# Row maxima of layer 1's attention: one reduction for both heads of a pair instead of one for each head

**Profiler page.** The page is one execution under the profiler, slowest core; times in us unless marked ns, Lnnn a source line. Parts: engine busy times, 40 slices in busy tenths (PEclk is TensorE's granted clock), DMA queues, the critical chain, the costliest instruction groups (busy, mean ns, idle before and its releaser), DMA issues. The chain is left out here.

```text
span 1749.9 us, 23211 instructions
## 1 busy us (share of the span) xinstructions
PE 1463.4 (84%) x7796; PEld 718.3 (41%) x7796; DVE 1015.4 (58%) x1630; ACT 784.7 (45%) x1112; POOL 527.1 (30%) x530
## 2 busy tenths in 40 slices
PE   5987879888749899995578788887799997998988
PEld 1334324334224466663243434443344443444443
DVE  4756766657447789988563645453524346345354
ACT  2824725526327988885132332322222442432453
POOL 1410703505217722220589996000302003011000
PEclk8998998988879999998688998998898998998999
DMA  7990020000005511113331100010300010010000
GB/s 249 281 62 1 24 87 6 18 0 16 10 9 178 175 62 49 56 41 105 102 88 34 40 17 25 17 27 1 116 1 1 1 60 0 0 60 0 0 13 12
DMA packets 81012, 89.40 MB, mean 51 GB/s; under 512 B 32022, under 2 KB 66470, under 8 KB 79398
## 3 DMA queue, kind: packets, MB, share of 16 engines
q1 hardware_dynamic: 72534, 71.18, 15.9%
q0 software_dynamic: 5328, 15.62, 2.7%
q10 hardware_dynamic: 3072, 1.58, 0.4%
HBM read 52.80 MB, written 29.18 MB: 47 GB/s over the span
## 5 line engine op out<-in xcount | busy, mean ns | idle before, releaser
L1889 ACT ACTIVATE l_prob<-ps 128x1280 f32<-128x1280 f32 x64 | 79.2, 1237 | 161.1 <-PE ps L1774 161.1
L1400 DVE TENSOR_SCALAR_CACHE_REDUCE below<-mag_w,trial 128x2048 bf16<-128x2048 f32 x62 | 145.3, 2343 | 1.6 <-DVE trial L1392 0.2
L1323 ACT ACTIVATE rows<-mag_w,trial 128x2048 bf16<-128x2048 f32 x62 | 124.3, 2005 | 33.9 <-DVE trial L1392 31.6
L1967 DVE TENSOR_REDUCE l_mx<-ps 128x1 f32<-128x128 f32 (+3 forms) x256 | 108.7, 482 | 50.8 <-PE ps L1752 50.8
L2514 DVE SCALAR_TENSOR_TENSOR c_h_lo<-ps,c_h_hi 128x512 f16<-128x512 f32 x96 | 65.3, 688 | 125.3 <-ACT c_h_hi L2412 125.2
L2412 ACT ACTIVATE c_h_hi<-ps 128x512 f16<-128x512 f32 x96 | 57.0, 596 | 173.3 <-PE ps L2249 173.3
L2247 PE MATMUL ps<-c_h_hi,net_hi 128*128 128x512 f16 x256 | 102.1, 399 | 31.7 <-DVE c_h_lo L2514 26.2
L878 POOL TENSOR_TENSOR prob<-prob,causal 128x256 f32<-128x256 f32 x64 | 52.1, 814 | 225.4 <-DVE prob L722 223.9
L2672 POOL TENSOR_TENSOR type_hi<-type_stage,zero 128x4096 f16<-128x4096 f32 x4 | 28.1, 7036 | 291.5 <-DMA type_stage<-in_type_wo 242.5
L2248 PE MATMUL ps<-c_h_lo,net_hi 128*128 128x512 f16 x256 | 101.6, 397 | 0.0
L2249 PE MATMUL ps<-c_h_hi,net_lo 128*128 128x512 f16 x256 | 101.2, 395 | 0.0
(11 more groups left out here) (433 smaller groups left out, 3861.6 us busy)
## 6 DMA issues: line engine op xcount, KB each, us to landing
slots<-rows SPq DMA_DIRECT2D x1, 17280.0 KB, 67.7
w_first<-in_experts SPq DMA_DIRECT2D x48, 256.0 KB, 3.5
x_row<-slots SPq DMA_DIRECT2D x39, 128.5 KB
w_hi<-routed_out SPq DMA_DIRECT2D x8, 512.0 KB, 7.4
type_stage<-in_type_wi SPq DMA_DIRECT2D x4, 1024.0 KB, 4.8
type_stage<-in_type_wo SPq DMA_DIRECT2D x4, 1024.0 KB, 6.8
prob<-in_l_up SPq DMA_DIRECT2D x1, 2304.0 KB, 8.3
mag_w<-in_f_w SPq DMA_DIRECT2D x2, 1024.0 KB
```

The costliest lines, as they stand in the source:

```text
L1323: act.activation(marks, mag[2][:, :], ACT.Sign, bias=trial[:, 2 + i:3 + i].bitcast(F32), scale=-1.0, accum_out=count[:, 2 + i:3 + i]).then ...
L1400: dve.tensor_scalar(below[:, :], values[:, :], limit, 0.0, ALU.is_lt, ALU.add, accum_out=into).then_inc(counted, 1)
L1889: act.activation(prob[:, h % SLOTS, :], sc_ps[:, 0:SCW], ACT.Exp, scale=HD ** -0.5).then_inc(exp_done, 1)
L1967: dve.tensor_reduce(mx[:, p % 2, qt, a:a + 1], ps[:, tile % 4, 0:qt * P + P], AX, ALU.max).then_inc(row_max, 1)
```

**Old kernel.**

| what | value |
|---|---|
| median of 3 runs | 1758.98 us (1753.38 to 1760.79) |
| profiled execution, own time | 1751.66 us |
| its span | 1749.9 us |
| busy in the span | PE 1463.4 us (84%), DVE 1015.4 us (58%), ACT 784.7 us (45%), POOL 527.1 us (30%) |
| layer 1 attention | about 875 to 1215 us of the span |
| PE busy in 1061 to 1115 us (the heads of one batch) | 40.59 of 54.00 us, granted clock 0.97 |
| PE busy in 874 to 925 us (the heads of the first batch) | 39.79 of 51.00 us, granted clock 0.89 |
| DVE L1967 (row maxima), whole kernel | 256 instructions, 108.7 us, mean 482 ns; 50.8 us idle before them, ended by PE L1752 |

**Task.**

```python
def _L1_attn_ref(x, Wq, bq, Wk, bk, Wv, bv, Wo, bo):
    B, S, D = x.shape
    H, Hd = (N_HEADS, HEAD_DIM)          # 16, 16
    q = (x @ Wq + bq).reshape(B, S, H, Hd).transpose(0, 2, 1, 3)
    k = (x @ Wk + bk).reshape(B, S, H, Hd).transpose(0, 2, 1, 3)
    v = (x @ Wv + bv).reshape(B, S, H, Hd).transpose(0, 2, 1, 3)
    scores = jnp.einsum('bhsd,bhtd->bhst', q, k) / jnp.sqrt(jnp.float32(Hd))
    causal = jnp.tril(jnp.ones((S, S), dtype=bool))
    scores = jnp.where(causal, scores, jnp.float32(-jnp.inf))
    attn = jax.nn.softmax(scores, axis=-1)
    out = jnp.einsum('bhst,bhtd->bhsd', attn, v)
    out = out.transpose(0, 2, 1, 3).reshape(B, S, D)
    return out @ Wo + bo
```

**Change tried.** The tiles of row scores are laid out anew. A tile now holds one query tile of both heads of the pair, side by side: 2 x 128 and 2 x 256 columns in one bank each, 2 x 384 and 2 x 512 columns over two banks. Which banks these are alternates with the pair. One `tensor_reduce` with two outputs replaces two with one output each, so a pair has 4 of them and not 8. TensorE does the same matmuls in another order and signals once a tile, after both heads. Of pair p + 1 the query tiles 0 and 1 come before the first scores of pair p, tile 2 after these and before the weighing, tile 3 after it.

```diff
+    def row_tile(p, qt):
+
+        n = qt * P + P
+        if qt < 2:
+            return ps[:, 2 * (p % 2) + qt, 0:2 * n].rearrange("p (a n) -> p a n", a=2)
+        first = 2 * ((p + 1) % 2) if qt == 2 else 2 * (p % 2)
+        return ps[:, first:first + 2, 0:n]
...
-        def row_scores(b, p, a, half):
-
-            if a == half == 0:
+        def row_scores(b, p, qt):
+
+            if qt == 0:
                 pe.wait_ge(stack_in[p % STACKS], (b * (PAIRS // STACKS) + p // STACKS + 1) * 16 * STACK_DMAS)
                 pe.wait_ge(second_in[p % STACKS], (b * (PAIRS // STACKS) + p // STACKS + 1) * 16 * SECOND_DMAS)
                 if p == 0:
                     pe.wait_ge(qk_lo_done, (b + 1) * 2 * DC)
-            for qt in range(2 * half, 2 * half + 2):
-                tile = 2 * NT * p + NT * a + qt
-                n = qt * P + P
-                if tile >= 4:
-                    pe.wait_ge(row_max, b * 2 * NT * PAIRS + tile - 3)
-                o = ps[:, tile % 4, :]
-                pe.matmul(o[:, 0:n], q_st[:, p % STACKS, qt * P:qt * P + P], k_st[:, p % STACKS, a, 0:n], start=True, stop=False)
-                pe.matmul(o[:, n - P:n], identb[:, :], later_key[:, :], start=False, stop=True).then_inc(pe_row, 1)
+            if qt == 3 or p >= 1:
+                pe.wait_ge(row_max, b * NT * PAIRS + NT * p + (0, 0, 0, 2)[qt])
+            n = qt * P + P
+            for a in range(2):
+                o = row_tile(p, qt)[:, a, :]
+                pe.matmul(o, q_st[:, p % STACKS, qt * P:qt * P + P], k_st[:, p % STACKS, a, 0:n], start=True, stop=False)
+                mm = pe.matmul(o[:, n - P:n], identb[:, :], later_key[:, :], start=False, stop=True)
+            mm.then_inc(pe_row, 1)
...
-            for a in range(2):
-                row_scores(b, 0, a, 0)
-                row_scores(b, 0, a, 1)
+            for qt in range(NT):
+                row_scores(b, 0, qt)
             for p in range(PAIRS):
                 ahead = p + 1 < PAIRS
                 shift(b, p)
                 if ahead:
-                    row_scores(b, p + 1, 0, 0)
+                    row_scores(b, p + 1, 0)
+                    row_scores(b, p + 1, 1)
                 scores(b, 2 * p)
                 if ahead:
-                    row_scores(b, p + 1, 0, 1)
+                    row_scores(b, p + 1, 2)
                 if p >= 2 and p % 2 == 0:
                     weigh(b, p // 2 - 1, p)
                 if ahead:
-                    row_scores(b, p + 1, 1, 0)
-                if ahead:
-                    row_scores(b, p + 1, 1, 1)
+                    row_scores(b, p + 1, 3)
                 scores(b, 2 * p + 1)
...
-        def maxima(b, p, a):
+        def maxima(b, p):
             for qt in range(NT):
-                tile = 2 * NT * p + NT * a + qt
-                dve.wait_ge(pe_row, b * 2 * NT * PAIRS + tile + 1)
-                dve.tensor_reduce(mx[:, p % 2, qt, a:a + 1], ps[:, tile % 4, 0:qt * P + P], AX, ALU.max).then_inc(row_max, 1)
+                dve.wait_ge(pe_row, b * NT * PAIRS + NT * p + qt + 1)
+                dve.tensor_reduce(mx[:, p % 2, qt, :], row_tile(p, qt), AX, ALU.max).then_inc(row_max, 1)
...
         def heads(b):
-            maxima(b, 0, 0)
-            maxima(b, 0, 1)
+            maxima(b, 0)
             turn_maxima(b, 0)
             for p in range(PAIRS):
                 dve.wait_ge(pe_shift, b * PAIRS + p + 1)
                 dve.tensor_tensor(q_st[:, p % STACKS, :], ps[:, 7, :], q_st[:, p % STACKS, :], ALU.add).then_inc(shifted, 1)
                 if p + 1 < PAIRS:
-                    maxima(b, p + 1, 0)
-                    maxima(b, p + 1, 1)
+                    maxima(b, p + 1)
                     turn_maxima(b, p + 1)
```

More of the change, by code:

```diff
@@ L1824, in spread_sums @@
             if type(b) is int:
-                pe.wait_ge(row_max, (b + 1) * 2 * NT * PAIRS)
+                pe.wait_ge(row_max, (b + 1) * NT * PAIRS)
             else:
@@ L1961, in low_parts @@
                                          ALU.add, ALU.subtract).then_inc(qk_lo_done, 1)
-        def maxima(b, p, a):
+        def maxima(b, p):
             for qt in range(NT):
-                tile = 2 * NT * p + NT * a + qt
-                dve.wait_ge(pe_row, b * 2 * NT * PAIRS + tile + 1)
-                dve.tensor_reduce(mx[:, p % 2, qt, a:a + 1], ps[:, tile % 4, 0:qt * P + P], AX, ALU.max).then_inc(row_max, 1)
+                dve.wait_ge(pe_row, b * NT * PAIRS + NT * p + qt + 1)
+                dve.tensor_reduce(mx[:, p % 2, qt, :], row_tile(p, qt), AX, ALU.max).then_inc(row_max, 1)
         def turn_maxima(b, p):
-            dve.wait_ge(row_max, b * 2 * NT * PAIRS + 2 * NT * (p + 1))
+            dve.wait_ge(row_max, b * NT * PAIRS + NT * (p + 1))
             if p >= 2:
```

**After the run.** Change in run time: -0.61%.

Ten runs of the changed kernel have a median of 1746.04 us (1738.85 to 1757.62), ten of the kernel before 1757.76 us (1752.13 to 1760.79). The ratio is 0.9939, 95% interval [0.9914, 0.9964]. In a second comparison, made with the experiments, the changed kernel took 1748.86 us beside 1754.05, a ratio of 0.9970 [0.9944, 0.9997]. The profiled execution took 1747.23 us with a span of 1745.1 us.

What follows compares the result with a forecast made beforehand. It took a loop through VectorE's row maxima in the layer 1 heads as the bound. Savings over pairs without and with weighing, first pair and opening maxima sum to 2.15 us a batch, 8.6 in four: 1750.5 us, range 1743.5 to 1758.

Steps and rivals of the forecast that it cites:

- the half per cent to which its chances were tied: Whole kernel: chance 0.45 of faster by over 0.5%, 0.47 of within 0.5%, 0.08 of slower by over 0.5%.
- That VectorE sets the loop: Layer 1 heads: a loop through VectorE sets the pace, TensorE stood 25.3 us before the transposes, so shorter maxima shorten it.
- The price of a maximum: VectorE row maxima: 1.04 ns a column and some 149 ns fixed; overlapping in a row, about 0.07 us each.
- A pair without weighing: Maxima behind the scores fall from 2.75 to about 2.07 us, tile 2 is ready 0.22 later: net 0.45 us, 3 a batch.
- one with weighing: After a weighing, maxima fall from 1.68 to about 1.2 us, row scores need some 0.4 more: net 0.1, 3 times.
- the first pair of a batch: First pair of each batch, often at the lower clock: 0.25 us saved.
- the opening maxima: Maxima that open a batch: about 0.25 us saved.
- That the exponentials would not become the limit: Layer 1 loop: two rounds of scores and exponential take some 4.7 us, the new loop 5.0.
- The way to slower: At 1.2 GHz, 0.43 us more row scores make tile 3 late; with slower columns too, pairs lose 0.2 us, kernel 1766.
- The other half of it: Slower case's second condition: longer tiles also reduce more slowly per column; with late tile 3, each pair loses 0.2 us.
- half the instructions go: VectorE row maxima: the columns reduced stay the same while half the instructions go.
- 0.68 us behind the scores: Pair without weighing: two instructions of 1792 columns remain behind the scores, about 2.07 us for 2.75, saving 0.68.

**Why the prediction was right.**

Of 1758.98 us before, the prediction took 8.6 and forecast 1750.5 us (1743.5 to 1758). Measured were 1746.04 us, 11.7 less than the 1757.76 beside it, and 1748.86, 5.2 less than 1754.05, in a second comparison. The two fall on either side of the half per cent to which its chances were tied.

The main cause: VectorE's row maxima stand in a serial loop of the layer 1 heads (maxima of a pair, turned into rows for a matmul, transposed and added to the queries, scores, next row scores, next maxima), and the new order on TensorE moves 384 of the 2176 columns that VectorE reduced behind the scores ahead of them, into time in which it was idle. Merging two instructions into one is the smaller part. At full clock, for a pair without weighing, in the last batch (us):

| kernel | maxima begin after the turned maxima | they take | the pair |
|---|---|---|---|
| before | 2.61 | 2.74 (six) | 5.39 |
| new places, each head reduced as it is ready, nothing merged | 2.61 | 2.22 (four) | 4.86 |
| new places, both heads awaited, nothing merged | 2.83 | 2.22 (four) | 5.08 |
| as changed: both heads awaited, merged | 2.83 | 2.09 (two) | 4.95 |
| merged, tile 1 behind the scores | 2.73 | 2.73 (three) | 5.49 |

So the place gives 0.53 us, waiting for both heads takes 0.22, and merging gives back 0.13: 0.44 in all. The 0.22 us was measured once more with one tile changed back: as changed, but with query tile 2 alone signalled and reduced head by head, the maxima begin at 2.61 us and the pair takes 4.80. In a pair with weighing the three are 0.29, -0.27 and 0.06 (7.11, 6.82, 7.09, 7.03 us). Over whole runs, the new place with nothing merged measured 0.9938 [0.9912, 0.9964] of before, the change 0.9939 [0.9914, 0.9964] in one comparison and 0.9970 [0.9944, 0.9997] in another, and merging with tile 1 moved behind the scores 1.0044 [1.0016, 1.0072]. Whole runs thus show that the place gives the gain without any merging; that place alone is faster than the change is shown in the loop and not in whole runs, where the intervals overlap.

**That VectorE sets the loop** was read from the 25.3 us that TensorE waited before the transposes. It held: in every row of the table the start and the length of the maxima add up to the pair less 0.03 or 0.04 us, and the start stayed at 2.61 or at 2.83 us when the maxima became shorter, so that each shortening came back whole. The wait itself was no measure of the gain: with the change it rose to 30.2 us while the loop became shorter. TensorE's wait for the shifted queries fell from 17.7 to 10.4 us at the same time.

**The price of a maximum**, 1.04 ns a column, 149 ns fixed and 0.07 us for each more in a row, held with two outputs over two banks: 416, 682, 957 and 1220 ns over 256 to 1024 columns, and 2.09 us for two of 1792 columns together where 2.07 was forecast. (The prediction gave the 0.07 us to each of six; they come out as 2.75 us only if the first has its whole 149 ns, and so its 2.07 is reckoned.) The four instructions take 0.13 us more, 0.065 each. The Trainium skill, "Vector Engine (DVE) Microarchitecture Reference", section "Measured stream behaviour on trn2", has 1.0417 ns a column and about 75 ns an instruction after queue overlap. The trace agrees in the slope, with 1.05 ns a column, and comes out slightly lower in the fixed part, with 65 ns for each further instruction in a row.

**A pair without weighing** was to save 0.45 us and saved 0.44; **one with weighing** 0.1, and it saved 0.08; **the first pair of a batch**, at the lower clock, 0.25, and it saved 0.29 in the last batch (6.39 to 6.10); **the opening maxima** 0.25, and they saved 0.22. The last batch saved 1.84 + 0.22 = 2.06 us for the 2.15 forecast. Four times that is 8.2 us, or 0.9953 of before. Both measured intervals hold it. But that is the last batch, in which GpSimd is idle. Over all four batches the pairs were to save 7.6 us; they saved 7.24 in one profile of the changed kernel and 4.26 in the other. The first pairs took 6.41, 6.10, 6.00 and 6.10 us in one and 6.41, 6.62, 7.10 and 5.84 in the other, for 7.11, 6.52, 6.43 and 6.39 before, so the 0.25 us is not shown by one pair. And the loop does not explain the whole 11.7 us of the first comparison: what is above some 8 us came from elsewhere, and that it fell on the side of the forecast is luck.

In a pair with weighing the prediction had 1.68 us of maxima become 1.2, and 0.4 us more of row scores ahead of them. They measured 1.23 and 0.44, which alone would be 0.01 saved; the rest is that 128 columns fewer of row scores now stand before the weighing, so that the row scores behind it start 5.01 us after the turned maxima and not 5.07.

**That the exponentials would not become the limit** held: in the changed kernel the exponential issued at 1160.47 ends at 1161.71, the shifted queries only at 1162.33, and the scores start at 1162.38. With tile 2 taken head by head the loop ran at 4.80 us with the same exponentials. Where the second scores of a pair did wait for an exponential (0.35 us), they started 2.27 us after the first (1162.38 to 1164.65); two such rounds are 4.54 us, by estimate, where the prediction had 4.7.

```profile
1160.47 1.24 ACT L1895 ACTIVATE l_prob<-ps 128x1280 f32<-128x1280 f32 x1 [0.79 <-PE ps L1782]
```

**The way to slower**, the lower clock making tile 3 late, came to pass in part: in the second profile of the changed kernel, in the first pair of the last batch, the two maxima behind the scores took 2.29 us there and not 2.09, as tile 3 came late:

```profile
1150.16 2.29 DVE L1972 TENSOR_REDUCE l_mx<-ps 128x2 f32<-128x768 f32 x2 [1.23 <-PE ps L1759]
```

Even so the pair took 5.84 us, less than the 6.39 before, and at full clock tile 3 was never late in the last batches (2.09 us). The other half of it, a longer tile that reduces more slowly per column, is refuted by the price above.

**What the prediction did not separate:** it opened with "half the instructions go", while its 0.68 us behind the scores (0.65 measured) was one figure for moved columns and for saved instructions. Its sum was right, but 0.52 of the 0.65 us came from the new place (2.74 to 2.22: 384 columns at 1.04 ns are 0.40, two instructions moved ahead with them 0.13) and 0.13 from merging. Read as "fewer instructions, less time", those words would forecast a gain for a kernel that merges but leaves tile 1 behind the scores, and it ran slower than before.

**What stays open.** The new places with both heads awaited and two reductions measured 1.0007 [0.9981, 1.0033], where its loop at full clock saved 43.88 - 42.60 = 1.28 us a batch, 5.1 us or 0.997 of before. Its profiled execution lost 2.49 us against the kernel before in the first batch alone (46.03 to 48.52), both at a granted clock of 0.92. Of these, 2.4 us are the instructions that turn the maxima, which took 4.79 us in that batch and 2.37 in the same batch of the kernel before. One profile does not say whether that is chance or belongs to the kernel.

Open too is whether the changed order costs time elsewhere. The expert networks took 521.5 us in the one profile of before and 523.9 to 530.8 in all seven of the changed kernel and its variants. No run tests this. Against a large cost of that kind stands the kernel with the new places alone: its loop saves 4 x (43.88 - 40.91) = 11.9 us, or 0.9932 of before, and whole runs gave 0.9938 [0.9912, 0.9964].

**What to carry to other kernels.**

When a reduction sits in a loop between two engines, ask first which of its columns must be reduced after the step that the other engine waits for, and move the rest into the time that the reducing engine idles; here that was worth four times the merging of instructions. Merging instructions over two producers' tiles has a price: the first tile's work can't begin before the last tile is there, and that price (0.22 us) was above the gain (0.13 us) here. Merge where the input is long ready, and leave apart the one that the engine is waiting for.

**What the runs showed of the hardware.**

The stretches that the change does not touch move more than the change is worth: the same instructions of the expert networks took 521.5 us in the profile of before, and 523.9 to 530.8 in those of the changed kernel and its variants, at granted clocks of 0.93 to 0.95. One profile of before cannot tell whether that difference is chance. The first pair of a batch took 4.80 us in the last batch and 6.07 in the one before it, in one execution with tile 2 taken head by head; the granted clock was 0.72 in the slower and 1.00 in the faster:

```profile
1048.83:1054.90 6.07, 5.30 (x36) 3.31 (x36) 4.19 (x8) 1.35 (x2) 5.91 (x6) 0.72 0.00 0
1137.51:1142.31 4.80, 3.81 (x36) 2.44 (x36) 3.95 (x8) 1.38 (x2) 0.00 (x0) 1.00 0.00 0
```

The instruction that turns the maxima (128x8, f16 out of f32) takes 0.17 or 0.18 us in every pair of the last batch, where GpSimd does nothing. In the three batches before, where GpSimd is at work, it took up to 1.16 us. In the eight profiles it took over 0.75 us 26 times, and each time it ended 0.02 to 0.04 us behind the end of a GpSimd instruction, as here in the second profile of the changed kernel:

```profile
1058.53 1.15 POOL L2053 TENSOR_TENSOR n_size<-n_size,n_small 128x512 f32<-128x512 f32 x1
1058.63 1.08 DVE L1978 TENSOR_SCALAR mx_rows<-l_mx 128x8 f16<-128x8 f32 x1
```

The maxima themselves, which read PSUM, do not show this: their means over all batches (682 and 1220 ns) are those of the last. Why is not shown; no run leaves GpSimd's work out. The instruction stands in the loop, and its seven times in a batch came to some 1.2 us in the last one and to between 1.2 and 4.8 in the others.

A claim of half a per cent rests on many runs, or on the same pair of instructions read at the same clock; whole spans of single profiles say little.
